# Four idle products ahead of the lift products, and weight pieces loaded behind the taps

**Profile.** How to read it: one execution, slowest core, us unless ns; L and a number is a source line. 1 busy time by engine, 2 the same in 40 slices (tenths; PEclk the granted TensorE clock), 3 DMA queues, 4 the chain that set the end, 5 groups by cost and what they waited for, 6 DMA issues and landing times.

```text
span 172.8 us, 2505 instructions; the slowest of 8 cores (169.7 to 172.8 us)
## 1 busy us (share of the span) xinstructions
PE 166.2 (96%) x940; PEld 136.1 (79%) x940; DVE 76.2 (44%) x187; ACT 54.6 (32%) x101; POOL 72.4 (42%) x81
## 2 busy tenths in 40 slices
PE   7999999999999999999999999999999999999980
PEld 7988777989788888888888888888888899967410
DVE  7826379256504430404040943404354474583540
ACT  4116369305115314327131323010600000617640
POOL 5935840029924385381625627960020000260063
PEclk9999999999999999999999999999999999999997
DMA  2898968934599975315050000000026416462023
GB/s 81 154 259 211 295 222 229 253 125 137 152 231 312 241 251 185 113 69 186 0 182 0 0 0 0 4 0 0 0 92 179 120 44 168 131 165 82 0 98 145
DMA packets 15243, 22.10 MB, mean 128 GB/s; under 512 B 1952, under 2 KB 10656, under 8 KB 14976
## 3 DMA queue, kind: packets, MB, share of 16 engines
q1 hardware_dynamic: 10912, 13.07, 27.0%
q10 hardware_dynamic: 3680, 6.78, 12.9%
q0 software_dynamic: 640, 2.10, 3.7%
HBM read 14.87 MB, written 3.15 MB: 104 GB/s over the span
## 4 chain that ended last, share of the span: by engine, by line
PE 93%; DVE 1%; ACT 1%; POOL 1%; issue 1%; POOLq 1%
PE bank L1027 16%; PE bank L1026 16%; PE bank L1025 16%; PE bank L946 11%; PE bank L1275 5%; PE bank L752 4%; PE bank L1137 3%; PE bank L1290 2%; PE bank L649 2%; PE bank L650 2%; PE bank L423 2%; PE bank L644 1%; ACT z_hi L967 1%; PE bank L1306 1%; POOL out_y L1129 1%; PE bank L658 1%
## 5 line engine op out<-in xcount | busy, mean ns | idle before, releaser
L1021 POOL TENSOR_TENSOR u_lo<-raw,u_hi 128x1024 fp32r<-128x1024 f32 (+1 forms) x11 | 25.8, 2346 | 44.1 <-ACT d_hi L1015 30.0
L1025 PE MATMUL bank<-z_hi,u_hi 128*128 128x512 f32 x80 | 31.1, 389 | 0.0
L1026 PE MATMUL bank<-z_lo,u_hi 128*128 128x512 f32 x80 | 31.1, 389 | 0.0
L1027 PE MATMUL bank<-z_hi,u_lo 128*128 128x512 f32 x80 | 31.1, 389 | 0.0
L1442 DVE TENSOR_TENSOR hid<-hid,bank 128x512 f32<-128x512 f32 (+1 forms) x11 | 7.6, 687 | 47.3 <-PE bank L1027 47.3
L946 PE MATMUL bank<-taps,xin 128*126 128x128 f32 (+1 forms) x192 | 23.4, 275 | 0.0
L946 PEld LDWEIGHTS bank<-taps,xin 128*126 128x126 f32 (+1 forms) x192 | 22.4, 190 | 0.7 <-issue 0.4
L1359 ACT ACTIVATE hid<-bank 128x512 f32<-128x512 f32 (+1 forms) x11 | 6.6, 598 | 38.1 <-PE bank L1027 33.5
L1026 PEld LDWEIGHTS bank<-z_lo,u_hi 128*128 128x128 f32 x80 | 15.0, 188 | 3.1
L1025 PEld LDWEIGHTS bank<-z_hi,u_hi 128*128 128x128 f32 x80 | 15.0, 188 | 3.1
L1027 PEld LDWEIGHTS bank<-z_hi,u_lo 128*128 128x128 f32 x80 | 15.0, 188 | 3.1
(11 more groups left out here) (178 smaller groups left out, 248.9 us busy)
## 6 DMA issues: line engine op xcount, KB each, us to landing
raw<-in_gu ACTq DMA_DIRECT2D x7, 512.0 KB, 4.0
raw<-in_dn ACTq DMA_DIRECT2D x7, 256.0 KB, 4.5
raw<-in_gu SPq DMA_DIRECT2D x3, 512.0 KB, 7.5
taps<-taps SPq DMA_DIRECT2D x8, 192.0 KB, 3.5
taps<-taps SPq DMA_DIRECT2D x4, 288.0 KB, 3.5
xin<-in_xc SPq DMA_DIRECT2D x1, 1024.0 KB, 9.6
res<-in_xr SPq DMA_DIRECT2D x1, 1024.0 KB, 6.8
x_rows<-res SPq DMA_DIRECT2D x4, 256.0 KB, 2.3
```

What stands on the lines that cost most here:

```text
L1021: last = G.tensor_tensor(low, src, high.bitcast(F32), ALU.subtract)
L1025: MM(dst, a_hi, b_hi, start=first, stop=False)
L1026: MM(dst, a_hi, b_lo, start=False, stop=False)
L1027: return MM(dst, a_lo, b_hi, start=False, stop=final)
```

**Timings so far.**

| | us |
|---|---|
| measured, median of 3 runs | 175.23 (174.98 to 178.0) |
| the profiled execution | 174.66 |
| its span, slowest core (core 0) | 172.8 |
| its fastest core (core 6) | 169.7 |
| TensorE busy in the span | 166.2 (96%) |
| longest share of the chain that ended last | TensorE, 93% |

**Task.**

```
def reference(x, cond_512, L0_..., L1_...):      # x: 128 x 32 x 512, cond_512: 128 x 64
    # _L0_cond_ref and _L1_cond_ref are the same function: four layers on 32 channels
    for i, typ in enumerate(('same', 'upsample', 'same', 'downsample')):
        s = style @ mod_w[i].T + mod_b[i]
        weight = SCALE * w[i] * s[:, None, :, None]                  # one filter of 3 taps per sample
        weight = weight * rsqrt(sum(weight * weight, (2, 3)) + EPS)[:, :, None, None]
        out = conv / conv_transpose+blur / blur+strided conv (out, weight) + b[i]
    # L0 ffn, on rows of 512:
    h = silu(x @ gate.T) * (x @ up.T)                                # inner width 1376
    y = h @ w_down.T
    # L1 ffn: t = x[:, perm]; 16 heads 32 -> 128 -> gelu -> 32; back by argsort(perm)
    ...
    x = x + _L0_ffn_ref(_L0_cond_ref(x, cond_512, ...), ...)
    x = x + _L1_ffn_ref(_L1_cond_ref(x, cond_512, ...), ...)
    return x
```

**Change tried.** It does three things. The idle products after the first sums become four, directly behind them, and the one product before and the one after `style_sums` go. On the SyncE queue, piece 0 is issued after the first half's six tap shifts and pieces 1 and 2 after the second half's. On ScalarE, the high part of piece 2 is made after `rows_by_act`, no longer ahead of it.

```
-                for c in range(RAWS):
-                    load_piece(sp, c)
                 for hh in range(2):
                     shift_taps(sp, 0, hh)
+                    for c in ((0,), range(1, RAWS))[hh]:
+                        load_piece(sp, c)
...
                 first_sums(pe, bank[6])
+                keep_warm(WARM_UPS[2])
                 second_lifts(pe, 0)
                 second_lifts(pe, 1)
-                keep_warm(WARM_UPS[2])
                 style_sums(pe, bank[5])
-                keep_warm(WARM_UPS[3])
                 step(pe, 0, 0)
...
-                for c in range(UBUFS):
+                for c in range(UBUFS - 1):
                     piece_high(act, c)
                 rows_by_act(act, 0)
+                piece_high(act, UBUFS - 1)
                 z_high_parts(act, 0)
...
-WARM_UPS = (6, 3, 1, 1)
+WARM_UPS = (6, 3, 4)
```

**Forecast.** TensorE was taken to bound the changed stretch, with the slowest core setting the time. A convolution start 2.4 us earlier, less 0.5 for a new wait, left about 1.9: 175.2 becomes 173.3 us, range 172.1 to 175.4.

**After the run.** Slower: a run takes 2.0% more time than it did.

The changed kernel takes 178.61 us (median of 4 runs, 177.61 to 178.87; two further executions took 178.67 and 181.81) against 175.10 us for the kernel before, measured beside it. The ratio is 1.020, with a 95% interval of 1.016 to 1.025: slower by about 2%, though the interval leaves open which side of 2% it is. Some executions of any kernel here are slowed by a few us on some cores; the medians include them and the ratios leave them out, so a ratio is not exactly that of the medians beside it. The profiled execution took 177.61 us.

The account below looks back on a forecast made before the run.

Parts of the forecast that it names:

- The wait on ScalarE: Pieces 1 and 2 land around 34 to 38, when ScalarE must copy rows and high parts; 0.5 us taken off the gain.
- the gain of 2.4 us on the slowest core: Convolution start: 28.0 to 28.3 on every core, against 30.59 on the slowest before; 2.4 us less.
- Two kinds of start, and the slowest core sets the time: First lifts: core 0, at low clock, reaches the convolution at 30.59 without wait; core 1, at high clock, at 29.63 after idling.
- With the weight pieces behind the taps, a core at the high level loses its wait of 2.0 us: Ahead of the convolution: an early core at the high clock loses most of its 2.02 us wait for the taps' transfers.
- the 0.4 us that the idle products were to add there: At the high clock the four idle products add about 0.4 us, moving the convolution's start from 27.6 to 28.0.
- The second half's taps are in time: Convolution, second half of the samples: the prediction names no wait for these taps and gives no size.
- The four idle products make all cores start at the high level: After the first sums: TensorE's dense work lasts longer, so cores that started like core 0 should start like core 1.
- The idle products cost 1.1 us at the low level: After the first sums: four products take 2.1 us at the low clock, 1.1 net of the two products removed.
- The strongest way to the other side, 176.2 us: Some core stays at low clock until after 13 us, pays 1.1 us, has no tap wait to win back; ends at 176.2.

**Why the prediction was wrong.**

The prediction said 173.3 us (172.1 to 175.4) and gave "slower by over 2%" a chance of 0.02. The measured 178.61 us is slower by 2.0%. Two terms of its sum failed. The wait on ScalarE, put at 0.5 us, was 1.3 to 1.7 on most cores; it is the main cause of the loss, since the moved loads alone lose as much as the whole change, and lose nothing once this wait is taken away. And the gain of 2.4 us on the slowest core did not come, because one core still started at TensorE's low clock level and was made 2.1 us later by the idle products. On the slowest profiled core the two together, 2.07 and 1.31 us, are nearly all of the 3.56 us by which its feed-forward began later. The steps one by one:

- *Two kinds of start, and the slowest core sets the time.* Right. In the kernel before, two cores began the convolution at 30.6 without a wait, having started at the low clock level (told by the pair of 256-column products, 1.06 us for 0.70), and six at 27.9 to 29.6 after waiting for the taps.

- *With the weight pieces behind the taps, a core at the high level loses its wait of 2.0 us.* Right, and by a little more than the sum had it (28.0 to 28.3). On all seven such cores of the changed kernel the convolution begins at 27.5 to 27.8: the 0.4 us that the idle products were to add there did not show.

- *A new wait on ScalarE costs 0.5 us.* This term was mis-sized, and what it stands for is the main cause of the loss. ScalarE's copy of the edge rows stands in program order behind the high part of weight piece 1. That piece is now issued behind twelve tap shifts and had landed at 37.0 to 41.6 us, where the prediction had 34 to 38. On one core ScalarE stood 4.97 us for it, and began the copy more than 3 us after the rows were ready. The Trainium skill, "TensorE: Matmul & The Clock Gate", section "Architectural detail: the array is 16× 32×32, not 1× 128×128", calls ScalarE's queue strictly first in, first out; this trace agrees. TensorE waited 1.3 to 1.7 us for the copy on seven of eight cores and 0.24 us on the eighth. With the loads alone moved and the idle products as before, the kernel took 178.65 us, as long as the whole change. With the same loads and the rows' copy put ahead of piece 1's high part, it took 175.66 us, the same as before (ratio 1.002, 0.998 to 1.005). With the whole change and the rows' copy put ahead, it took 176.89 us, against 178.61: 1.7 of the 3.5 us of loss.

- *The second half's taps are in time.* This was assumed without a term. They stand behind weight piece 0, and four cores waited 0.5 to 3.3 us ahead of the third group of convolution products, the first that needs them. With the loads alone moved and piece 0 put behind these taps as well, this wait was gone on every core, but the kernel took 179.83 us: TensorE now waited up to 3.29 us for the rows' copy. And in the run of 175.66 us, with the copy put ahead of piece 1's high part, the late taps were still there (2.33 us on one core) and nothing was lost. So it is a second wait, which does not decide the loss.

- *The four idle products make all cores start at the high level.* Wrong. The three profiled executions with them each had one core that started at the low level and began the convolution at 32.7 to 33.0 (3 of 24 cores). The five with the old idle products had 9 of 40 that did, beginning at 30.6 to 30.9, and 2 more that reached the high level, lost it again at about 8 and 9 us and began at 28.8 and 29.2. Whether the four products help at all is open, but one late core is enough to set the time. On the three late cores TensorE was busy nearly without a gap from 1.04 us on, and the four products (eight instructions, 2.08 us for 1.16 on the other cores) ran at the low level from first to last, so they closed no gap. All eight cores issue the same products, so the products alone don't fix the level. The Trainium skill, in the section "What's actually happening" of the same page, says that what the chip watches runs freely and doesn't restart with the kernel, so the moment of change varies from run to run; the traces agree so far as the cores of one execution reach the high level at different times.

- *The idle products cost 1.1 us at the low level.* Too small. Such a core begins the convolution at 32.7 to 33.0 in place of 30.6 to 30.9, 2.1 us later. Its lift products begin 0.74 us later (11.77 for 11.03), and the low level also lasts longer: the pair of 256-column products at 14.9 still takes 1.22 us, where the pair at 13.8 before took 0.70. With the idle products alone the kernel took 176.40 us against 174.84 (ratio 1.013, 1.004 to 1.021).

- *The strongest way to the other side, 176.2 us.* It had a core that stays at the low level, pays for the idle products and has no wait to win back, which is what happened; 176.2 (its own terms add to 176.3) is near the 176.40 us of the idle products alone. That the two agree is partly luck, since the cost on such a core was 2.1 us and not 1.1. It left out the ScalarE wait, and the stated range ended below it, at 175.4. The main cause stood in the prediction as a small deduction from a gain.

The gain itself was also not to be had on the slowest core. When both new waits were removed (but for 0.90 us on one core) and the idle products left as before, the cores at the high level began the feed-forward up to 2 us earlier, but the time stayed at 175.46 us. The low-level core had no wait for taps before, so taps that land earlier give it nothing.

What stays open: the two causes do not add up. The loads cost 1.8% and the idle products 1.3% by themselves, but together 2.0%. The profiles show one way in which this came about. With the loads alone, the slowest core waited 1.86 us for the copy and then lost the high clock level, so that its next 24 products took 4.14 us for 2.81; with the whole change, the slowest core began 2.07 us later, waited 1.31 us and kept its level. Both began the feed-forward at nearly the same time, 50.4 and 50.2 us. Each is one core of one execution, and this was not tested by itself.

**What to carry to other kernels.**

When a transfer is moved later, follow its piece to every engine that consumes it and look at what stands behind that consumer in program order: a copy that needs nothing of the transfer waits with it. Time the issue of the transfers ahead of it too: the twelve tap shifts alone held the queue for 8.5 to 9.3 us ahead of piece 1. In a kernel on many cores, size a change on the core that is slowest before it, and ask whether that core has the wait at all.

**What the runs showed that was not expected.**

A wait of TensorE can cost more than its length. In the changed kernel, core 2 waited 3.32 us and its next 24 products took 4.24 us, where the same products took 2.82 to 2.89 on the cores that waited 1.64 us or less. With the idle products alone put in, core 1 waited 2.51 us for taps, and its next 24 products took 4.39 us for 2.92. The windows of that core (columns: stretch, its length, busy time of TensorE, weight loads, VectorE, ScalarE and GpSimd, the granted clock, DMA share, GB/s):

```profile
27.60:30.10 2.50, 0.04 (x1) 0.00 (x0) 0.51 (x4) 1.10 (x2) 0.00 (x0) 0.95 1.17 233
30.10:34.50 4.40, 4.35 (x25) 4.35 (x26) 0.00 (x0) 0.00 (x0) 0.00 (x0) 0.64 1.00 268
34.50:42.00 7.50, 7.24 (x65) 7.05 (x63) 4.68 (x14) 1.18 (x2) 3.14 (x2) 1.00 0.03 11
```

The granted clock is 0.64 of full speed over the stretch behind the wait: most of it ran at the lower level, 1.2 of 2.4 GHz. A wait of 2.33 us lost the level in one run and one of 2.34 us kept it in another, and the wait of 1.86 us told above lost it too, so the length alone does not decide.

At the start of the kernel the granted clock does not show this. On core 5 of the changed kernel it reads 1.00 from 12.0 to 16.8 us, where two 256-column products take 1.22 us against 0.70 at the high level. There the durations of products of one shape tell the level, and the clock column doesn't. That such durations do mean the low level shows on a core that reached the high one and lost it again: in the run of 175.66 us, core 4 has 0.53 in the column from 9.0 to 12.4 us, and the same pair takes 1.12 us there.
